# DMA transposes of the second layer norm moved from SyncE's queue to ScalarE's, with two more edits to ScalarE's order of work

## The chip, the cores and the metric

One Trainium2 chip, 8 cores, each running the same program on its own data. The time is that of the slowest core, in device microseconds (us). There is no traffic between cores; two cores hold the two halves of one sequence, and each is given the 32 rows ahead of its own half (the halo) by the host.

## The reference, cut to what matters

```python
x = x + attn(layernorm(x), w_lin)          # x: (4, 4096, 1024)
x = x + ffn(layernorm(x), weight, alpha, bias)

# attn: 16 heads of 64 channels, 31 taps
w  = softmax((h @ w_lin.T).reshape(B, T, 16, 31))      # over the 31 taps
out[t, head] = sum_k w[t, head, k] * h[t - 30 + k, head]

# ffn: weights quantized to -1, 0, 1 by 0.7 * mean(|w|)
out = h @ (ternary(weight) * alpha).T + bias
```

## The kernel before

A core has T = 2048 rows of C = 1024 channels, as 16 tiles of 128 rows in `xs`. Tiles 0 to 7 come in by four loads of two tiles each (two on SyncE's queue, two on ScalarE's); then ScalarE issues the ffn weight `wTf` (L403, 4 MB) and tiles 8 to 15 (L407, 4 MB). VectorE reduces |wTf| (L310) to the threshold; ScalarE and VectorE then make the ternary weight `wtern` in eight rounds (L448, L449, L327). After them VectorE takes the statistics of tiles 8 to 15 (L137, L138).

**First norm and projection.** ScalarE normalizes tile i (`xn1`, L423 for tiles 0 to 3, L506 for 4 to 15). After each four tiles, a window, it writes them to the DRAM buffer `xn1d` (L428, L511). SyncE reads each window back with eight DMA transposes (L207, 512 x 128 each) into `xn1T`. TensorE's `wproj_tile(i)` (L599) multiplies a transposed tile by `wlTb` into one of two PSUM buffers. ScalarE's `exp_act(i)` (L465) takes the exponential into `wpad`, VectorE's `norm_tile(i)` (L344 to L350) divides by the sum, and for each pair of tiles ScalarE's `stage_wr(b)` (L487, L491) writes the pair to the DRAM buffer `stage`. `wpad` holds two tiles, so `exp_act` of a pair waits until the write of the pair before has landed. In the loop over i (from L497) ScalarE alternates: normalize tile i, then `exp_act(i - 4)`, with `stage_wr` after each odd one. The second half's reciprocal deviations (L500, L502) are computed at i = 5.

**Banded weights.** `wet_xbar(b)` (L199, SyncE) is one large DMA transpose that reads the staged weights of a pair back as a banded matrix into one of three buffers: `wet` (two slots) and `wet3`. In SyncE's order the transposes of window q are followed by `wet_xbar(q)` for q = 0 to 2; `wet_xbar(3)` to `(7)` follow window 3, and wait for `agg` at 4(b - 2), that is for the matmuls that last read their buffer. `win_read(p)` (L480, ScalarE) loads the rows that the band needs into `wins`, five ahead and eleven more after the last `stage_wr`. TensorE's `agg_pair(i)` (L626) multiplies the two, after all 16 `wproj_tile`; VectorE adds the result to `xs` (L354) and takes statistics. From pair 2 on, `agg_pair` waits for that addition two pairs before, which VectorE does only after its last `norm_tile`.

**Second norm and ffn.** ScalarE normalizes window after window into one buffer `xn2r` (L556) and writes it to `xn2d` (L561); before the next window it waits for that write to land. SyncE reads each window back with eight DMA transposes (L221) into `xn2T`. TensorE works through the 16 tiles (L649 to L655), starting each window when its eight transposes have landed; tile i needs the PSUM buffers of tile i - 2 read. VectorE adds into `outst` (L391), which holds four tiles: tile i from 4 on waits for `od` at 16((i - 4)//2 + 1), that is for the output store of its slot. ScalarE issues the eight output stores (L570), after its four windows; each waits for its two tiles and for the store before.

Of the kernel before, what the change touches and what calls it, by code (L numbers as in the profile page):

```python
# [12 lines left out]
T = 2048  # L13
C = 1024
# [4 lines left out]
NT = 16  # L19
# [7 lines left out]
N_WB = NSUB // WET_BATCH  # L27
# [5 lines left out]
def build_nc(level=LVL_FULL, tap=None):  # L33
    nc = bass.Bass("TRN2", target_bir_lowering=False)

    x_d = nc.dram_tensor("x", [T, C], F32, kind="ExternalInput")
# [8 lines left out]
    xn2_d = nc.dram_tensor("xn2d", [T, C], BF16, kind="Internal")  # L45
# [19 lines left out]
    xs = al("xs", [128, NT * C], F32)  # L65
# [48 lines left out]
    sems = {}  # L114
# [51 lines left out]
    @block.sync  # L166
    def _(sync):
        sync.dma_start(halox[:], halo_d[:]).then_inc(sems["ldh"], 16)
        for q_ in (0, 2):
            sync.dma_start(  # L170
                bass.AP(xs, 2 * q_ * C, [[NT * C, 128], [C, 2], [1, C]]),
                bass.AP(x_d, 2 * q_ * 128 * C, [[C, 128], [128 * C, 2], [1, C]]),
            ).then_inc(xqs[q_], 16)

        if level >= 3:
            sync.wait_ge(sems["gz"], 1)
            sync.dma_start(bass.AP(xn1_d, 2080 * C, [[C, 64], [1, C]]),
                           wpad[0:64, 0:C]).then_inc(sems["stl"], 16)
            sync.dma_start(bass.AP(stage_d, 131136, [[BPITCH, 8], [P_SUB, 4], [1, 64]]),
                           bass.AP(wpad, 0, [[2 * WROW, 8], [64, 4], [1, 64]])).then_inc(sems["stl"], 16)  # L180
            sync.dma_start(bass.AP(stage_d, 4 * P_SUB, [[BPITCH, 8], [1, 1536]]),
                           wpad[0:8, 0:1536]).then_inc(sems["stl"], 16)

        def wet_xbar(b):
            sync.wait_ge(stgs[b], 32)
            if b <= 1:
                sync.wait_ge(sems["tern"], 8)
            if b == 2:
                sync.wait_ge(sems["tern"], 8)
                sync.wait_ge(x1ds[2], 16)  # L190
            if b >= 3 and level >= 4:
                sync.wait_ge(sems["agg"], 4 * (b - 2))
                sync.wait_ge(wetbs[b - 3], 16)
            src = bass.AP(stage_d, b * BPITCH, [[128, WET_ROWS_PAD], [1, 128]])
            if b % 3 == 2:
                dst = wet3[:, 0:WET_ROWS_PAD]
            else:
                dst = wet[:, (b % 3) * WET_ROWS_PAD:(b % 3 + 1) * WET_ROWS_PAD]
            sync.dma_start(dst, src, transpose=True).then_inc(wetbs[b], 16)  # L199

        if level >= 2:
            n_wb = (N_WB if level >= 4 else 1) if level >= 3 else 0
            for q_ in range(4):
                sync.wait_ge(x1ds[1 + q_], 16)
                for cc in range(8):
                    src_ = bass.AP(xn1_d, (32 + 512 * q_) * C + 128 * cc, [[C, 512], [1, 128]])
                    sync.dma_start(xn1T[:, cc * T + 512 * q_: cc * T + 512 * (q_ + 1)],  # L207
                                   src_, transpose=True).then_inc(x1ts[q_], 16)
                if q_ < 3 and q_ < n_wb:
                    wet_xbar(q_)  # L210
            for b in range(3 if n_wb > 3 else n_wb, n_wb):
                wet_xbar(b)

        if level >= 5:
            for w in range(4):
                if w == 0 and level >= 4:
                    sync.wait_ge(sems["agg"], 24)
                sync.wait_ge(x2ws[w], 16)
                for cc in range(8):
                    src = bass.AP(xn2_d, 512 * w * C + 128 * cc, [[C, 512], [1, 128]])  # L220
                    sync.dma_start(xn2T[:, cc * T + 512 * w: cc * T + 512 * (w + 1)],  # L221
                                   src, transpose=True).then_inc(xnts[w], 16)

# [171 lines left out]
    def _(scalar):  # L397
        for q_ in (1, 3):
# [2 lines left out]
                bass.AP(x_d, 2 * q_ * 128 * C, [[C, 128], [128 * C, 2], [1, C]]),  # L401
            ).then_inc(xqs[q_], 16)
        scalar.dma_start(  # L403
            bass.AP(wTf, 0, [[8 * C, 128], [C, 8], [1, C]]),
            bass.AP(wT_d, 0, [[C, 128], [128 * C, 8], [1, C]]),
        ).then_inc(sems["ldw"], 16)
        scalar.dma_start(  # L407
            bass.AP(xs, 8 * C, [[NT * C, 128], [C, 8], [1, C]]),
            bass.AP(x_d, 8 * 128 * C, [[C, 128], [128 * C, 8], [1, C]]),
        ).then_inc(sems["ldx2"], 16)  # L410
        scalar.wait_ge(sems["ln1s"], 1)
        scalar.activation(scr1[:, 0:9], scv1[:, 0:9], ACT.Ln, bias=cst[:, 0:1])
        scalar.drain()
# [81 lines left out]

        nextp = 0
        for i in range(4, NT):  # L497
            if i == 5:
                scalar.wait_ge(sems["ln1s"], 2)
                scalar.activation(scr1[:, 9:17], scv1[:, 9:17], ACT.Ln, bias=cst[:, 0:1])  # L500
                scalar.drain()
                scalar.activation(scr1[:, 9:17], scr1[:, 9:17], ACT.Exp, scale=cst[:, 1:2])  # L502
                scalar.drain().then_inc(sems["rinv1"], 1)
            if i == 8:
                scalar.wait_ge(sems["cols1"], 2)
            scalar.activation(xn1[:, i * C:(i + 1) * C], xs_t(i), ACT.Identity,  # L506
                              bias=scn1[:, i + 1:i + 2], scale=scr1[:, i + 1:i + 2]).then_inc(sems["xn1a"], 1)
            if level >= 2 and i % 4 == 3:
                w = i // 4
                scalar.drain()  # L510
                scalar.dma_start(  # L511
                    bass.AP(xn1_d, (32 + 512 * w) * C, [[C, 128], [128 * C, 4], [1, C]]),
                    bass.AP(xn1, 4 * w * C, [[NT * C, 128], [C, 4], [1, C]]),
                ).then_inc(x1ds[1 + w], 16)
            if level >= 2:
                j = i - 4
                exp_act(j)
                if level >= 3 and j % 2 == 1:
                    stage_wr(j // 2)
            if level >= 2 and i % 4 == 3:  # L520
                w = i // 4
                while nextp < 5 and 128 * nextp + 258 <= 32 + 512 * (w + 1):
                    win_read(nextp)
                    nextp += 1
        if level >= 2:
            exp_act(12)
            exp_act(13)
            if level >= 3:
                stage_wr(6)
            exp_act(14)  # L530
            exp_act(15)
            if level >= 3:
                stage_wr(7)
        if level >= 3:
            while nextp < 16:
                win_read(nextp)
# [2 lines left out]
        if level >= 5:  # L539
            scalar.wait_ge(sems["ln2s"], 1)  # L540
            scalar.activation(scr2[:, 0:8], scv2[:, 0:8], ACT.Ln, bias=cst[:, 0:1])
            scalar.drain()
            scalar.activation(scr2[:, 0:8], scr2[:, 0:8], ACT.Exp, scale=cst[:, 1:2])
            scalar.drain().then_inc(sems["rinv2"], 1)
            scalar.wait_ge(sems["cols2"], 1)
            for i in range(NT):
                if i == 8:
                    scalar.wait_ge(sems["ln2s"], 2)
                    scalar.activation(scr2[:, 8:16], scv2[:, 8:16], ACT.Ln, bias=cst[:, 0:1])
                    scalar.drain()  # L550
                    scalar.activation(scr2[:, 8:16], scr2[:, 8:16], ACT.Exp, scale=cst[:, 1:2])
                    scalar.drain().then_inc(sems["rinv2"], 1)
                    scalar.wait_ge(sems["cols2"], 2)
                if i >= 4:
                    scalar.wait_ge(x2ws[i // 4 - 1], 16)
                scalar.activation(xn2r[:, (i % 4) * C:(i % 4 + 1) * C], xs_t(i), ACT.Identity,  # L556
                                  bias=scn2[:, i:i + 1], scale=scr2[:, i:i + 1]).then_inc(sems["xn2a"], 1)
                if i % 4 == 3:
                    w_ = i // 4
                    scalar.drain()  # L560
                    scalar.dma_start(  # L561
                        bass.AP(xn2_d, 4 * w_ * 128 * C, [[C, 128], [128 * C, 4], [1, C]]),
                        bass.AP(xn2r, 0, [[4 * C, 128], [C, 4], [1, C]]),
                    ).then_inc(x2ws[w_], 16)
            if level >= 6:
                for w in range(8):
                    scalar.wait_ge(sems["outs"], 4 * (w + 1))
                    if w > 0:
                        scalar.wait_ge(sems["od"], 16 * w)
                    scalar.dma_start(  # L570
                        bass.AP(out_d, 2 * w * 128 * C, [[C, 128], [128 * C, 2], [1, C]]),
                        bass.AP(outst, ((2 * w) % 4) * C, [[4 * C, 128], [C, 2], [1, C]]),
                    ).then_inc(sems["od"], 16)
# [116 lines left out]
```

## Time and profile before

| | us |
|---|---|
| time of the kernel before, median of 2 | 414.78 (414.2 to 415.35) |
| time of the profiled execution | 417.7 |
| its span on the slowest core (core 7) | 416.1 |
| spans of the eight cores | 408.1 to 416.1 |
| busy on core 7: PE / DVE / ACT | 163.5 / 132.5 / 71.3 |

All times below are of core 7 and count from the start of its span. "ACTq" and "SPq" are the queues (sequencers) of ScalarE and SyncE, which issue their instructions in order; a row with such a name and a DMA is the time its issue took, not the transfer. A timeline merges like instructions; the number behind x counts them.

### The profile page before, as it was taken

To read this page: it belongs to the slowest core of one execution; us is meant where nothing else is said; L and a number is where in the kernel's file an instruction comes from. 1 tells how busy PE (TensorE), PEld (TensorE's weight loads), DVE (VectorE), ACT (ScalarE), POOL (GpSimd) and SP (SyncE) were. 2 spreads that over 40 slices of the span, in tenths; PEclk is the share of its full clock that TensorE was granted. 3 is DMA by queue.
4 is the path that set the end of the run, shared out by engine and by line. 5 is a ranking of instruction groups with operands and counts; after the bars stand their busy time and mean duration, and the time that the engine had idled before them with its cause. 6 is when DMAs were issued, how large, how long until landed. Compare 5 with 4: busy or idle time off the path is not lost.

```text
span 416.1 us, 2982 instructions; the slowest of 8 cores (408.1 to 416.1 us)
## 1 busy us (share of the span) xinstructions
PE 163.5 (39%) x940; PEld 93.0 (22%) x940; DVE 132.5 (32%) x250; ACT 71.3 (17%) x78; POOL 5.8 (1%) x8
## 2 busy tenths in 40 slices
PE   0000304313000530080049586029660049999990
PEld 0000001100000210030016485029660013433330
DVE  1462921582300023032003778007462003232321
ACT  0007067511210113023000100000004544000000
POOL 5000000000000000000000000000000000000000
PEclk9999855655555575575558555555555559999995
DMA  7999954005599946546724899999901678994422
GB/s 212 279 251 288 339 123 52 1 0 101 92 222 267 176 102 190 115 100 172 181 50 96 174 214 117 166 146 113 246 0 41 188 179 171 308 213 159 158 101 102
DMA packets 85544, 64.53 MB, mean 155 GB/s; under 512 B 69008, under 2 KB 70032, under 8 KB 85528
## 3 DMA queue, kind: packets, MB, share of 16 engines
q10 hardware_dynamic: 15728, 44.11, 37.5%
q1 hardware_dynamic: 68696, 19.21, 29.4%
q0 software_dynamic: 1104, 1.02, 1.8%
q8 instruction: 7, 0.11, 0.1%
q14 instruction: 9, 0.07, 0.1%
HBM read 23.14 MB, written 25.40 MB: 117 GB/s over the span
## 4 chain that ended last, share of the span: by engine, by line
DMA 27%; PE 24%; SPq 23%; DVE 9%; ACT 6%; issue 3%; DVEq 2%; ACTq 2%; POOLq 1%
SPq L199 11%; SPq L207 10%; DMA wlTb<-wlT 8%; DMA stage<-wpad 7%; DMA xn1d<-xn 4%; PE ps_wp L599 4%; PE ps_ff L649 4%; DMA wet<-stage 4%; PE ps_ff L651 4%; PE ps_wp L649 4%; PE ps_wp L651 3%; PE ps_at L626 3%; SPq L221 2%; DMA xn1T<-xn1d 2%; ACT wet L449 2%
## 5 line engine op out<-in xcount | busy, mean ns | idle before, releaser
L599 PE MATMUL ps_wp<-wlTb,xn1T 128*128 128x496 bf16 x128 | 40.6, 492 | 128.4 <-DMA xn1T<-xn1d 111.6
L626 PE MATMUL ps_at<-wins,wet 128*64 128x64 bf16 x512 | 51.2, 306 | 35.3 <-DMA wet<-stage 28.7
L626 PEld LDWEIGHTS ps_at<-wins,wet 128*64 128x64 bf16 x512 | 50.5, 216 | 36.2 <-issue 36.2
L599 PEld LDWEIGHTS ps_wp<-wlTb,xn1T 128*128 128x128 bf16 x128 | 15.0, 121 | 153.6 <-issue 147.3
L344 DVE TENSOR_REDUCE sumc<-wpad 128x16 f32<-128x496 bf16 x16 | 10.7, 669 | 113.2 <-ACT wpad L465 113.0
L649 PE MATMUL ps_ff<-wtern,xn2T 128*128 128x512 bf16 x64 | 25.6, 400 | 28.2 <-DMA xn2T<-xn2d 28.2
L354 DVE TENSOR_TENSOR xs<-ps_at,xs 128x1024 f32<-128x1024 f32 x16 | 19.6, 1222 | 35.2 <-PE ps_at L626 35.2
L137 DVE BATCH_NORM_STATS2 statsw<-xs 128x6 f32<-128x512 f32 x32 | 22.0, 687 | 16.5 <-DMA xs<-x 15.1
L465 ACT ACTIVATE wpad<-ps_wp,cstb 128x496 bf16<-128x496 f32 x16 | 10.7, 673 | 93.0 <-PE ps_wp L599 65.2
L556 ACT ACTIVATE xn2r<-xs,scn,scr 128x1024 bf16<-128x1024 f32 x16 | 18.5, 1230 | 41.0 <-DVEq L377 26.9
L651 PE MATMUL ps_ff<-wtern,xn2T 128*128 128x512 bf16 x64 | 25.5, 399 | 0.0
L649 PE MATMUL ps_wp<-wtern,xn2T 128*128 128x512 bf16 x64 | 24.3, 380 | 0.0
L651 PE MATMUL ps_wp<-wtern,xn2T 128*128 128x512 bf16 x64 | 24.3, 379 | 0.0
L138 DVE BATCH_NORM_STATS2 statsw<-xs 128x6 f32<-128x512 f32 x32 | 21.6, 676 | 0.0
L391 DVE TENSOR_TENSOR outst<-ps_ff,xs 128x512 f32<-128x512 f32 x16 | 10.3, 686 | 33.5 <-PE ps_ff L653 30.3
L582 PE MATMUL ps_wp<-wet,onesbc 128*1 128x496 bf16 x8 | 3.5, 611 | 42.3 <-DVEq L307 42.3
L506 ACT ACTIVATE xn<-xs,scn,scr 128x1024 bf16<-128x1024 f32 x12 | 14.8, 1235 | 22.8 <-issue 22.7
L391 DVE TENSOR_TENSOR outst<-ps_wp,xs 128x512 f32<-128x512 f32 x16 | 10.3, 686 | 22.1 <-PE ps_wp L653 22.1
L649 PEld LDWEIGHTS ps_ff<-wtern,xn2T 128*128 128x128 bf16 x64 | 6.5, 102 | 38.7 <-issue 32.7
L327 DVE TENSOR_TENSOR wtern<-wet 128x1024 bf16<-128x1024 bf16 x8 | 5.5, 692 | 19.4 <-ACT wet L449 19.4
L350 DVE TENSOR_TENSOR wpad<-wpad,recc 128x496 bf16<-128x496 bf16 x16 | 10.8, 677 | 1.6 <-issue 0.4
L582 PEld LDWEIGHTS ps_wp<-wet,onesbc 128*1 128x1 bf16 x8 | 0.9, 114 | 44.0 <-issue 44.0
(83 smaller groups left out, 98.4 us busy)
## 6 DMA issues: line engine op xcount, KB each, us to landing
stage<-wpad ACTq DMA_DIRECT2D x16, 512.2 KB, 6.2
wins<-xn1d ACTq DMA_DIRECT2D x16, 512.0 KB, 15.6
out<-outst ACTq DMA_DIRECT2D x8, 1024.0 KB, 4.7
wTf<-wT ACTq DMA_DIRECT2D x1, 4096.0 KB, 39.5
xs<-x ACTq DMA_DIRECT2D x1, 4096.0 KB, 50.4
xn2d<-xn2r ACTq DMA_DIRECT2D x4, 1024.0 KB, 5.4
xn1d<-xn ACTq DMA_DIRECT2D x3, 1024.0 KB, 5.1
xs<-x ACTq DMA_DIRECT2D x2, 1024.0 KB, 11.4
```

Source lines behind the costliest of these rows:

```text
L137: vector.bn_stats(statsw[p, slot * 12: slot * 12 + 6], src_half1)
L138: vector.bn_stats(statsw[p, slot * 12 + 6: slot * 12 + 12], src_half2)
L199: sync.dma_start(dst, src, transpose=True).then_inc(wetbs[b], 16)
L207: sync.dma_start(xn1T[:, cc * T + 512 * q_: cc * T + 512 * (q_ + 1)], src_, transpose=True).then_inc(x1ts[q_], 16)
L354: vector.tensor_tensor(xs_t(i), ps_at[i % 2][:], xs_t(i), ALU.add).then_inc(sems["x1"], 1)
L391: vector.tensor_tensor(outst[:, (i % 4) * C + hf * 512:(i % 4) * C + hf * 512 + 512], fb[hf][:], xs[:, i * C + hf * 512: i * C + hf * 512 ...
L506: scalar.activation(xn1[:, i * C:(i + 1) * C], xs_t(i), ACT.Identity, bias=scn1[:, i + 1:i + 2], scale=scr1[:, i + 1:i + 2]).then_inc(sems ...
L556: scalar.activation(xn2r[:, (i % 4) * C:(i % 4 + 1) * C], xs_t(i), ACT.Identity, bias=scn2[:, i:i + 1], scale=scr2[:, i:i + 1]).then_inc(s ...
L599: mm = tensor.matmul(pw[:, 0:F], xn1T[:, cc * T + i * 128:cc * T + (i + 1) * 128], wlTb[:, cc * F:(cc + 1) * F], start=(cc == 0), stop=(cc ...
L626: mm = tensor.matmul(pa[64 * jj:64 * jj + 64, h * R:(h + 1) * R], lhsT, rhs, start=True, stop=True)
L649: tensor.matmul(fb[0][:], lhs, wtern[:, cc * C:cc * C + 512], start=(cc == 0), stop=False)
L651: tensor.matmul(fb[1][:], lhs, wtern[:, cc * C + 512:cc * C + 1024], start=(cc == 0), stop=False)
```

## The change

Four edits, all in the order in which instructions are issued. No arithmetic changes.

1. ScalarE issues the load of tiles 8 to 15 ahead of the load of `wTf`.
2. The second half's reciprocal deviations are computed at i = 8 and no longer at i = 5.
3. `exp_act` and `stage_wr` leave the loop over i and follow it: ScalarE first normalizes and writes all of tiles 4 to 15 (with `win_read(0)` to `(4)` after the window of tiles 4 to 7), and then runs `exp_act(0)` to `exp_act(15)` with `stage_wr` after each odd one.
4. The 32 transposes of the second norm leave SyncE. ScalarE issues them after its four windows and ahead of the output stores. Ahead of the first it waits for `agg`, for all eight `wet_xbar` and for the last window of `xn1T`.

```diff
# SyncE
-        if level >= 5:
-            for w in range(4):
-                if w == 0 and level >= 4:
-                    sync.wait_ge(sems["agg"], 24)
-                sync.wait_ge(x2ws[w], 16)
-                for cc in range(8):
-                    src = bass.AP(xn2_d, 512 * w * C + 128 * cc, [[C, 512], [1, 128]])
-                    sync.dma_start(xn2T[:, cc * T + 512 * w: cc * T + 512 * (w + 1)],
-                                   src, transpose=True).then_inc(xnts[w], 16)
# ScalarE
         scalar.dma_start(
+            bass.AP(xs, 8 * C, [[NT * C, 128], [C, 8], [1, C]]),
+            bass.AP(x_d, 8 * 128 * C, [[C, 128], [128 * C, 8], [1, C]]),
+        ).then_inc(sems["ldx2"], 16)
+        scalar.dma_start(
             bass.AP(wTf, 0, [[8 * C, 128], [C, 8], [1, C]]),
             bass.AP(wT_d, 0, [[C, 128], [128 * C, 8], [1, C]]),
         ).then_inc(sems["ldw"], 16)
-        scalar.dma_start(
-            bass.AP(xs, 8 * C, [[NT * C, 128], [C, 8], [1, C]]),
-            bass.AP(x_d, 8 * 128 * C, [[C, 128], [128 * C, 8], [1, C]]),
-        ).then_inc(sems["ldx2"], 16)
...
         for i in range(4, NT):
-            if i == 5:
+            if i == 8:
                 scalar.wait_ge(sems["ln1s"], 2)
...
-            if i == 8:
                 scalar.wait_ge(sems["cols1"], 2)
...
-            if level >= 2:
-                j = i - 4
-                exp_act(j)
-                if level >= 3 and j % 2 == 1:
-                    stage_wr(j // 2)
-            if level >= 2 and i % 4 == 3:
-                w = i // 4
                 while nextp < 5 and 128 * nextp + 258 <= 32 + 512 * (w + 1):
                     win_read(nextp)
                     nextp += 1
         if level >= 2:
-            exp_act(12)
-            exp_act(13)
-            if level >= 3:
-                stage_wr(6)
-            exp_act(14)
-            exp_act(15)
-            if level >= 3:
-                stage_wr(7)
+            for j in range(NT):
+                exp_act(j)
+                if level >= 3 and j % 2 == 1:
+                    stage_wr(j // 2)
...
+            for w in range(4):
+                if w == 0:
+                    if level >= 4:
+                        scalar.wait_ge(sems["agg"], 24)
+                        for b_ in range(N_WB):
+                            scalar.wait_ge(wetbs[b_], 16)
+                    scalar.wait_ge(x1ts[3], 128)
+                scalar.wait_ge(x2ws[w], 16)
+                for cc in range(8):
+                    src = bass.AP(xn2_d, 512 * w * C + 128 * cc, [[C, 512], [1, 128]])
+                    scalar.dma_start(xn2T[:, cc * T + 512 * w: cc * T + 512 * (w + 1)],
+                                     src, transpose=True).then_inc(xnts[w], 16)
             if level >= 6:
                 for w in range(8):
                     scalar.wait_ge(sems["outs"], 4 * (w + 1))
```

## Rows read from the trace of the kernel before

**Rows 1.** The page's part 4, the chain that ended last, shares by engine.

```profile
DMA 27%; PE 24%; SPq 23%; DVE 9%; ACT 6%; issue 3%; DVEq 2%; ACTq 2%; POOLq 1%
```

**Rows 2.** Timeline of SyncE's queue: start, length (us), line, operation.

```profile
55.80 10.09 SPq L207 DMA_TRANSPOSE xn1T<-xn1d  x8
107.73 5.11 SPq L199 DMA_TRANSPOSE wet<-stage  x1
118.96 19.60 SPq L207 DMA_TRANSPOSE xn1T<-xn1d  x8
...
324.78 49.51 SPq L221 DMA_TRANSPOSE xn2T<-xn2d  x32
```

**Rows 3.** Timeline of TensorE, 60 to 320 us: start, length, operation, [idle before, releaser].

```profile
68.54 5.75 PE L599 MATMUL ps_wp<-wlTb,xn1T 128*128 128x496 bf16 x16 [13.72 <-DMA xn1T<-xn1d]
...
140.25 9.08 PE L599 MATMUL ps_wp<-wlTb,xn1T 128*128 128x496 bf16 x32 [42.21 <-DMA xn1T<-xn1d]
...
278.17 12.39 PE L626 MATMUL ps_at<-wins,wet 128*64 128x64 bf16 x128 [22.14 <-DMA wet<-stage]
```

**Rows 4.** The page's part 6, DMA issues: KB each, median us from issue to landing.

```profile
out<-outst ACTq DMA_DIRECT2D x8, 1024.0 KB, 4.7
wTf<-wT ACTq DMA_DIRECT2D x1, 4096.0 KB, 39.5
xs<-x ACTq DMA_DIRECT2D x1, 4096.0 KB, 50.4
...
xn1d<-wins ACTq DMA_DIRECT2D x1, 1024.0 KB, 14.6
```

**Rows 5.** Timeline of ScalarE and its queue, 2 to 240 us.

```profile
2.60 8.65 ACTq L407 DMA_DIRECT2D xs<-x  x1
...
91.85 0.30 ACT L500 ACTIVATE scr<-scv,cst 128x8 f32<-128x8 f32 x1 [10.89 <-DVEq L334]
...
149.15 0.62 ACTq L487 DMA_DIRECT2D stage<-wpad  x1
...
161.16 0.62 ACTq L487 DMA_DIRECT2D stage<-wpad  x1
...
223.27 0.60 ACTq L487 DMA_DIRECT2D stage<-wpad  x1
...
230.01 1.24 ACT L465 ACTIVATE wpad<-ps_wp,cstb 128x496 bf16<-128x496 f32 x2 [8.66 <-DMA stage<-wpad]
234.26 0.64 ACTq L487 DMA_DIRECT2D stage<-wpad  x1
```

**Rows 6.** The chain in order of time: start, length, what.

```profile
42.33 1.22 DVE redt L310
...
97.25 10.35 DMA stage<-wpad
...
223.90 5.96 DMA stage<-wpad
...
327.20 1.23 SPq L221
328.48 1.23 SPq L221
...
405.56 0.33 PE ps_wp L653
```

**Rows 7.** Timeline of ScalarE and its queue, from 315 us.

```profile
315.77 4.63 ACT L556 ACTIVATE xn2r<-xs,scn,scr 128x1024 bf16<-128x1024 f32 x4 [26.86 <-DVEq L377]
...
324.79 4.63 ACT L556 ACTIVATE xn2r<-xs,scn,scr 128x1024 bf16<-128x1024 f32 x4 [4.39 <-DMA xn2d<-xn2r]
```

**Rows 8.** TensorE's first matmul of the ffn, timeline.

```profile
338.44 0.59 PE L649 MATMUL ps_ff<-wtern,xn2T 128*128 128x512 bf16 x1 [28.24 <-DMA xn2T<-xn2d]
```

**Rows 9.** Stretches of time; last three columns: granted clock, DMA share, GB/s.

```profile
206.00:212.00 6.00, 0.00 (x0) 0.00 (x0) 0.00 (x0) 0.00 (x0) 0.00 (x0) 0.50 0.54 106
...
340.00:350.00 10.00, 10.00 (x39) 3.73 (x38) 2.58 (x4) 4.64 (x4) 0.00 (x0) 0.86 0.79 188
```

## The prediction

> **What bounds the kernel now.** I read the chain first, by engine: DMA and SyncE's queue hold half of it [rows 1], so this kernel is set by the order in which transfers are issued and land. Then the queues' timelines. SyncE has three parts: windows of the first norm from 55.8 us, each tied to ScalarE's writes; the `wet` transposes; and the 32 transposes from 324.78 [rows 2]. TensorE shows what each holds up: it waits 42.2 us for window 1, and 22.1 us for `wet` at 278.17 [rows 3]. On ScalarE a stage write comes every 234.26 - 223.27 = 11.0 us where nothing else is in the way [rows 5], as exponential, two normalizations and the landing of the write (5.96 us in the chain, [rows 6]) follow each other. From 338.44 on TensorE works without a gap to 405.9 [rows 6, 8], and 416.1 - 405.9 = 10.2 us remain. So the edits act on two stretches: the front, up to the last stage write at 234.26, which paces everything to the second norm, and the tail from 315.77, where the second norm begins [rows 7].
>
> **Edit 1, the loads.** The load of tiles 8 to 15 landed at 2.60 + 50.4 = 53.0, `wTf`, issued half a microsecond earlier, at about 41.6 [rows 4, 5]. Both are 4 MB, so with the order turned `wTf` should land at 53.0. VectorE's reduction began at 42.33 [rows 6] and would begin at 53.1: 10.8 us later. The threshold, the ternary weight and the second statistics follow it in order, and so the second reciprocal moves from 91.85 [rows 5] to 102.6. That the other load comes early helps nobody, as its statistics stand behind the ternary weight on VectorE. Bounds: 0 (if landings did not follow issue order) and 10.8. I take 10.8: the write of window 0, issued after both loads, took 14.6 us to land [rows 4], until SyncE read it at 55.80 [rows 2], just behind the second of them.
>
> **Edits 2 and 3, the front.** With nothing to wait for in between, ScalarE normalizes tiles 8 to 15 in two runs of 4.63 us (the length of such a run in [rows 7]) with a drain and a write after each: from 103.4 to about 113.8. Then come `exp_act(0)` and (1), and the first stage write at 113.8 + 4.2 = 118.0 (4.2 from 230.01 to 234.26, [rows 5]). In the kernel before its landing began at 97.25 [rows 6], so at first it is later. Its second half is issued 0.7 later and lands 6 to 10.35 us after that [rows 6]; I take 8.5: 127.2. SyncE then issues `wet_xbar(0)`, 5.1 us [rows 2], and window 1 from 132.3. A window took 68.54 - 55.80 = 12.7 us from first issue to TensorE with nothing beside it, and 140.25 - 118.96 = 21.3 with reads of `wins`, a stage write and `wet` beside it [rows 2, 3]. Now the reads of `wins` are over (issued near 100, under the second statistics), so I take 14.5: 146.8, 6.5 us later than before. Stage write 2 follows 149.15 - 140.25 = 8.9 later [rows 3, 5]: 155.7.
>
> From here the gain comes. Windows 2 and 3 have long been written, so SyncE goes on to them without waiting for ScalarE. Window 2, behind `wet_xbar(1)`, should be ready near 162, where write 2 lands at about 163, and window 3 near 181, where tile 12 wants it near 200. So five more stage writes follow at 11.0 us, with 0.2 for contention: the last at 155.7 + 5 x 11.2 = 211.7, against 234.26. The front gains 22.5 us. Its bounds, from the same rows: all at the short end (6; 12.7; 11.0) gives 206.4, a gain of 28; all at the long end (10.35; 21.3; and 12.0, from 149.15 to 161.16) gives 224, a gain of 10.
>
> What is late next: `agg_pair(2)` needs VectorE's additions, which follow its last normalization, and `wet_xbar(4)`, whose landing ends the 22.1 us wait, follows pairs 2 and 3. It keeps its distance to the last stage write. A little is lost on TensorE, whose last projection tiles now come singly after idle time; I give 0.5 us. The aggregation and so the start of the second norm come 22 us earlier: 315.77 - 22.
>
> **Edit 4, the tail,** in times of the trace of before (22 is taken off at the end). A window of the second norm took 324.79 - 315.77 = 9.0 us [rows 7]. Without transposes beside its writes the four write issues end near 315.77 + 3 x 9.0 + 4.7 + 0.4 = 347.9, and with a dozen waits that are already met the first transpose is issued at 348.5, where it was at 324.78. Nothing forces that: window 0 has landed at 324.7, its transposes only stand behind three more windows on ScalarE. An issue comes every 328.48 - 327.20 = 1.28 us [rows 6], 32 take 40.5; with the last write beside the first of them I add 1.5: the queue is free at 390.5. Bounds: 40.5 and the 49.5 that they held SyncE [rows 2].
>
> The output stores now stand behind these 32. TensorE gets window 0 near 362 and runs tiles 0 to 5, but VectorE may write tile 4 into `outst` only when the first store has landed, and tile 6 needs tile 4's PSUM. The store is issued at 390.5 and lands 4.7 later by [rows 4]; I take 5.2, and 1.4 for VectorE: TensorE goes on at 397.1. By then it has been idle for some 15 us. The granted clock after such a wait is the lower one (1.2 GHz), as the 0.86 of 340 to 350 shows, which begins in it [rows 9]; I add 2.2. Ten tiles remain; all 16 took 405.9 - 338.4 = 67.5, less that 2.2 is 4.08 each: 40.9. TensorE ends at 440.2 and the span 10.2 later at 450.4. Against 416.1 the tail costs 34.3 us.
>
> The Trainium skill (DMA: Bandwidth & Descriptors, Queues, rings and completion order) says that each issuing sequencer has one ring per DMA engine, consumed in order. By it the first store would also wait for the data of the last transposes, now in its own ring, and land up to 2.7 us later (68.54 - 65.89, from the last issue of a window to TensorE, [rows 2, 3]), near 429; the landing behind both loads agrees with it. My sum has 0.5 of that.
>
> **Sum.** Span 416.1 - 22 + 34.3 = 428.4. The profiled execution took 1.6 us more than its span and stands at 417.7 where the median is 414.78, a factor of 0.993: (428.4 + 1.6) x 0.993 = 427.0 us. Of that, 3% above the median, the measurement can tell: below about 2%, or 8.3 us, it can't be told from no change.
>
> **Rivals.**
> *The issue on ScalarE's queue is quicker (not slower).* Place: the 32 issues. Only 0.54 of the DMA engines was busy while transposes alone ran [rows 9], so the issue, not the transfer, sets the 1.28 us, and if it fell to the transfer's share, 0.7 to 0.8, the tail would lose some 15 us: 412. It decides from 1.15 us on (each 0.1 is 3.2 us). Against it: plain DMAs of one kind show no quicker issue on ScalarE. 0.13.
> *The turned loads cost nothing.* Then the front gains 33: 416, no change. Against it the landings above. 0.12.
> *Windows, `wet` and stage writes crowd each other.* All queued back to back, they run at the long end throughout: gain 10, 439. For it: the 21.3 us window. 0.15.
> *Moving the transposes is free (faster).* ScalarE would be held no longer than by its own stores, the stores would not be late and TensorE would start as before after the norm: the tail costs nothing, and 22 us of front remain: (394.1 + 1.6) x 0.993 = 393. Against it: 32 issues held SyncE for 49.5 us, and nothing on a queue passes what stands before it. 0.04. The Trainium skill (DMA: Bandwidth & Descriptors, Issuing engines are not separate DMA queues) holds that the time an issue takes is usually small relative to the DMA. The trace disagrees: 1.28 us per issue, one after the other.
>
> **How the numbers follow.** The forecast holds 0.56. Its range, from the bounds of front and tail taken half, is 421 to 434; about 0.03 of it lies under 423. The range of all is 415 to 438: it takes in the turned loads, half of the crowding and half of the quicker issue, and leaves out 0.17. Faster: 0.04 + 0.01 of the quicker issue. Same: 0.12 + 0.12 + 0.03 = 0.27. Slower: 0.53 + 0.15 = 0.68.
>
> **What would show it.** `wTf` lands near 53 and L500 starts near 102.6. Windows 1, 2 and 3 follow each other on SyncE with no wait for `xn1d` of more than a few us. The last stage write is near 212; earlier than 206 or later than 224 says that the front is wrong. The second norm starts near 294. ScalarE issues 32 transposes in 40 to 43 us, TensorE has one gap of 10 to 20 us between tiles 5 and 6, with the clock at 1.2 GHz after it, and that gap ends right after the first output store lands. No such gap, or 32 issues in under 37 us, proves the tail wrong.

## The result and the profile after

| | us |
|---|---|
| kernel before, median of 10 | 415.52 (414.01 to 418.66) |
| changed kernel, median of 11 | 439.1 (435.35 to 449.98) |
| ratio | 1.0536 (95%: 1.0500 to 1.0571) |
| profiled execution of the changed kernel | 438.6, span 436.8 (core 2) |

The change makes the kernel slower by 5.4%, 22 us of 415.5. Forecast were 427.0 within 415 to 438, and slower. The medians count every execution, also those in which one die ran at a lower clock; the ratios leave these out, and 1.0536 of 415.5 is 437.8. The direction holds and so does the cost of the tail, but the front gained far less than forecast, and the loss is nearly twice the forecast one. The result lies at the very edge of the range (437.8 by the ratio, 439.1 by the median). The page of the changed kernel, part 4, the chain by engine (answers to [rows 1]), and part 6 (answers to [rows 4]):

```profile
DMA 29%; PE 14%; ACTq 14%; SPq 14%; ACT 10%; DVE 8%; issue 3%; DVEq 3%; another core or an unknown queue 3%; POOLq 1%
...
out<-outst ACTq DMA_DIRECT2D x8, 1024.0 KB, 4.1
xs<-x ACTq DMA_DIRECT2D x1, 4096.0 KB, 41.0
wTf<-wT ACTq DMA_DIRECT2D x1, 4096.0 KB, 51.8
```

SyncE's queue gave up share and ScalarE's went from 2% to 14%: that is where the transposes stand now. The two 4 MB loads exchanged their landings, as they should when one queue is served in order. ScalarE's timeline (answers to [rows 5, 7]):

```profile
2.63 8.55 ACTq L399 DMA_DIRECT2D wTf<-wT  x1
...
96.58 8.39 ACTq L472 DMA_DIRECT2D wins<-xn1d  x5
105.08 0.30 ACT L492 ACTIVATE scr<-scv,cst 128x8 f32<-128x8 f32 x1 [9.09 <-issue]
...
116.61 1.24 ACT L457 ACTIVATE wpad<-ps_wp,cstb 128x496 bf16<-128x496 f32 x2 [0.67 <-issue]
120.88 0.72 ACTq L479 DMA_DIRECT2D stage<-wpad  x1
...
163.10 0.60 ACTq L479 DMA_DIRECT2D stage<-wpad  x1
...
224.93 0.62 ACTq L479 DMA_DIRECT2D stage<-wpad  x1
...
300.64 4.63 ACT L536 ACTIVATE xn2r<-xs,scn,scr 128x1024 bf16<-128x1024 f32 x4 [26.88 <-DVEq L369]
...
334.93 43.08 ACTq L555 DMA_TRANSPOSE xn2T<-xn2d  x32
378.10 50.32 ACTq L562 DMA_DIRECT2D out<-outst  x8
```

`wTf` lands at 2.63 + 51.8 = 54.4. The last stage write comes at 224.93 (234.26 on the slowest core before) and the second norm starts at 300.64 (315.77): the front gained 15.1 us between the slowest cores. From there to the end it is 436.8 - 300.6 = 136.2 us instead of 100.3: the tail costs 35.9, and 35.9 - 15.1 = 20.8 is the difference of the spans, but for rounding. VectorE's timeline shows the gap in the ffn:

```profile
366.94 1.29 DVE L383 TENSOR_TENSOR outst<-ps_wp,xs 128x512 f32<-128x512 f32 x2 [2.80 <-PE ps_wp L645]
382.67 1.29 DVE L383 TENSOR_TENSOR outst<-ps_ff,xs 128x512 f32<-128x512 f32 x2 [14.45 <-DMA out<-outst]
383.88 1.28 DVE L383 TENSOR_TENSOR outst<-ps_wp,xs 128x512 f32<-128x512 f32 x2
```

The addition of tile 3 is followed by 14.45 us of waiting that the landing of an output store ends, and that store was issued at 378.10, the moment the 32 transposes were through. TensorE, which needs tile 4's PSUM buffer for tile 6, stood still for 8.88 us of that:

```profile
384.11 0.59 PE L641 MATMUL ps_ff<-wtern,xn2T 128*128 128x512 bf16 x1 [8.88 <-DVE outst L383]
```

The stretches behind it (last three columns: granted clock, DMA share, GB/s) show the clock at 1.2 GHz, half of 2.4, in the wait and for part of the restart at 384.11:

```profile
373.00:384.00 11.00, 2.18 (x9) 0.70 (x8) 1.33 (x3) 0.00 (x0) 0.00 (x0) 0.68 0.59 171
384.00:390.00 6.00, 5.89 (x20) 2.12 (x21) 1.38 (x3) 0.00 (x0) 0.00 (x0) 0.72 0.77 307
390.00:400.00 10.00, 9.95 (x45) 4.05 (x45) 3.64 (x6) 0.00 (x0) 0.00 (x0) 1.00 0.29 111
```

One core can mislead: core 7, on which the prediction was built, was the latest of the eight to reach the second norm. So I read the same rows on all cores of each kernel. Means over eight cores, in us; "pace" is the mean interval between stage writes 2 and 7, "tail" runs from the second norm to the end of the span. The lower eight kernels are the experiments below. The kernel before took 410.7 us beside the first four of them, 409.9 beside the others, and 415.5 beside the changed kernel, so the experiments are compared with each other first. The expected times of the first five experiments (no_swap to stores_sp) start from the 415.5.

| kernel | first round of the ternary weight | stage write 2 | stage write 7 | pace | second norm | tail |
|---|---|---|---|---|---|---|
| before | 54.4 | 147.0 | 232.7 | 17.1 | 309.2 | 102.9 |
| changed | 66.9 | 158.2 | 220.4 | 12.4 | 297.2 | 136.4 |
| no_swap | 53.7 | 143.9 | 205.5 | 12.3 | 278.8 | 135.9 |
| front_only | 53.9 | 144.4 | 205.8 | 12.3 | 279.2 | 100.9 |
| tail_only | 53.7 | 145.0 | 231.2 | 17.2 | 302.8 | 135.4 |
| swap_only | 65.1 | 155.0 | 239.8 | 17.0 | 311.8 | 100.3 |
| stores_sp | 64.8 | 155.4 | 215.2 | 12.0 | 286.6 | 124.5 |
| windows_first | 53.6 | 135.9 | 201.5 | 13.1 | 273.6 | 100.5 |
| two_pairs | 53.1 | 120.8 | 165.0 | 8.8 | 248.8 | 99.9 |
| third_write | 65.4 | 162.1 | 245.2 | 16.6 | 321.8 | 136.0 |

By the means, the front gained 12.0 and the tail cost 33.5. The stretches, too, differ from one group of measurements to the other: up to the second norm tail_only has the order of the kernel before, and reaches it at 302.8 against 309.2.

### The profile page after: what moved, and what is told of

The parts are those of the page before. It is cut to its first block, busy times and chain, and to the rows that moved or that the text cites. A ratio compares the mean times of both kernels' runs of the same rounds, so it can differ in the third digit from the quotient of the medians.

```text
span 436.8 us, 2985 instructions; the slowest of 8 cores (428.2 to 436.8 us)
## 1 busy us (share of the span) xinstructions
PE 164.6 (38%) x934; PEld 93.3 (21%) x940; DVE 132.0 (30%) x250; ACT 70.5 (16%) x78; POOL 5.8 (1%) x8
## 4 chain that ended last, share of the span: by engine, by line
DMA 29%; PE 14%; ACTq 14%; SPq 14%; ACT 10%; DVE 8%; issue 3%; DVEq 3%; another core or an unknown queue 3%; POOLq 1%
SPq L199 11%; DMA stage<-wpad 10%; ACTq L555 10%; DMA wlTb<-wlT 8%; DMA wet<-stage 3%; DMA xn2d<-xn2r 3%; PE ps_at L618 3%; ACT xn L497 3%; SPq L207 3%; ACT xn2r L536 2%; PE ps_ff L643 2%; PE ps_ff L641 2%; ACT wet L440 2%; PE ps_wp L641 2%
## 5 line engine op out<-in xcount | busy, mean ns | idle before, releaser
L643 PE MATMUL ps_ff<-wtern,xn2T 128*128 128x512 bf16 x64 | 26.6, 416 | 53.7 <-DMA xn2T<-xn2d 53.5
L346 DVE TENSOR_TENSOR xs<-ps_at,xs 128x1024 f32<-128x1024 f32 x16 | 19.6, 1223 | 29.4 <-PE ps_at L618 29.4
L641 PE MATMUL ps_wp<-wtern,xn2T 128*128 128x512 bf16 x62 | 23.6, 380 | 0.0
L497 ACT ACTIVATE xn<-xs,scn,scr 128x1024 bf16<-128x1024 f32 x12 | 13.9, 1228 | 0.9 <-issue 0.5
L302 DVE TENSOR_REDUCE redt<-wTf 128x1 f32<-128x1024 f32 x8 | 9.1, 1213 | 12.4 <-DMA wTf<-wT 12.4
L342 DVE TENSOR_TENSOR wpad<-wpad,recc 128x496 bf16<-128x496 bf16 x16 | 10.8, 676 | 1.6 <-issue 0.4
## 6 DMA issues: line engine op xcount, KB each, us to landing
wins<-xn1d ACTq DMA_DIRECT2D x16, 512.0 KB, 11.1
wTf<-wT ACTq DMA_DIRECT2D x1, 4096.0 KB, 51.8
xs<-x ACTq DMA_DIRECT2D x2, 1024.0 KB, 11.3
```

What stands on the lines that cost most here:

```text
L346: vector.tensor_tensor(xs_t(i), ps_at[i % 2][:], xs_t(i), ALU.add).then_inc(sems["x1"], 1)
L641: tensor.matmul(fb[0][:], lhs, wtern[:, cc * C:cc * C + 512], start=(cc == 0), stop=False)
L643: tensor.matmul(fb[1][:], lhs, wtern[:, cc * C + 512:cc * C + 1024], start=(cc == 0), stop=False)
```

## The experiments

**no_swap.** The two big loads back in their old order.

```diff
         scalar.dma_start(
-            bass.AP(xs, 8 * C, [[NT * C, 128], [C, 8], [1, C]]),
-            bass.AP(x_d, 8 * 128 * C, [[C, 128], [128 * C, 8], [1, C]]),
-        ).then_inc(sems["ldx2"], 16)
-        scalar.dma_start(
             bass.AP(wTf, 0, [[8 * C, 128], [C, 8], [1, C]]),
             bass.AP(wT_d, 0, [[C, 128], [128 * C, 8], [1, C]]),
         ).then_inc(sems["ldw"], 16)
+        scalar.dma_start(
+            bass.AP(xs, 8 * C, [[NT * C, 128], [C, 8], [1, C]]),
+            bass.AP(x_d, 8 * 128 * C, [[C, 128], [128 * C, 8], [1, C]]),
+        ).then_inc(sems["ldx2"], 16)
```

> The changed kernel with the two 4 MB loads back in their old order (edits 2, 3 and 4 stay). Theory A (each edit's term adds): wTf lands near 42 instead of 54, the second reciprocal starts near 94 instead of 104, the last stage write and the second norm come 11 to 12 us earlier, and the time is 425 to 428 us. Rival B (the load is hidden, the front is held by the crowding of windows, wet transposes and stage writes): no more than 3 us earlier, 434 to 438.

Measured: ratio 1.0249 (1.0173 to 1.0324), 421.0 us beside 410.7 of the kernel before. Against the 1.0536 of the changed kernel that is 0.0287, some 12 us. Of 415.5 the ratio makes 425.9. Theory A holds, B falls. The timeline of ScalarE on its slowest core (core 2):

```profile
84.05 6.25 ACTq L472 DMA_DIRECT2D wins<-xn1d  x5
91.52 0.30 ACT L492 ACTIVATE scr<-scv,cst 128x8 f32<-128x8 f32 x1 [8.06 <-DVEq L326]
```

Here the second reciprocal waits for VectorE's statistics (DVEq), while in the changed kernel "issue" ended its wait: the reads of `wins` in front of it, which wait for a write of `xn1d` to land, held ScalarE for 8.39 us and ended last. By the table that cost little: the ternary weight starts 12.5 us later than before, the reciprocal, at 103.9 on the mean against 91.0, 12.9.

**front_only.** The kernel before with edits 2 and 3: the loads and the last transposes as they were.

```diff
         for i in range(4, NT):
-            if i == 5:
+            if i == 8:
                 scalar.wait_ge(sems["ln1s"], 2)
...
-                exp_act(j)
...
+            for j in range(NT):
+                exp_act(j)
+                if level >= 3 and j % 2 == 1:
+                    stage_wr(j // 2)
```

> The kernel before with edits 2 and 3 alone (all normalization ahead of the exponentials). Theory A: the front gains its 12 us (mean over the cores) and the 11 to 12 us that the turned loads took, so 390 to 394 us, faster by 5 to 6%. Rival B (the new order itself gains only 12): 401 to 405. The tail from the second norm to the end stays at 100 to 107 us in both.

Measured: ratio 0.9344 (0.9267 to 0.9421), which is 383.8 of 410.7 us, faster by 27 (the median of all four executions is 388.2). That is 6.6%, a little more than theory A's 5 to 6%; rival B falls. Against tail_only, measured beside it, whose front is that of the kernel before, the second norm begins 302.8 - 279.2 = 23.6 us earlier, as A has it. The trace is less kind to the forecast's own terms: the last stage write is at 205.8, where the forecast without its load term has 211.7 - 10.8 = 200.9, though stage write 2 is at 144.4 against 144.9. All of that miss is in the pace.

**tail_only.** The kernel before with edit 4.

```diff
 # SyncE
-                sync.wait_ge(x2ws[w], 16)
...
-                    sync.dma_start(xn2T[:, cc * T + 512 * w: cc * T + 512 * (w + 1)],
-                                   src, transpose=True).then_inc(xnts[w], 16)
 # ScalarE, after its four windows
+                scalar.wait_ge(x2ws[w], 16)
...
+                    scalar.dma_start(xn2T[:, cc * T + 512 * w: cc * T + 512 * (w + 1)],
+                                     src, transpose=True).then_inc(xnts[w], 16)
```

> The kernel before with edit 4 alone (the 32 transposes on ScalarE's queue ahead of the stores). Theory A: the front is untouched, the stretch from the second norm to the end grows from some 103 to 136 us, time 447 to 451. Rival C (part of the 33 us comes from the front's new timing): the stretch grows by less than 28, time below 443.

Measured: ratio 1.0823 (1.0756 to 1.0890), 445.9 us, a little under the expected, as the kernel before took 410.7 here and not 415.5 (1.0823 of 415.5 is 449.7). The tail is 135.4 against 100.3 in swap_only, measured beside it: 35.1 us, and no_swap less front_only gives 35.0. Theory A holds, C falls. ScalarE's timeline on the slowest core (core 4):

```profile
337.85 4.63 ACT L547 ACTIVATE xn2r<-xs,scn,scr 128x1024 bf16<-128x1024 f32 x4 [4.50 <-DMA xn2d<-xn2r]
342.55 0.38 ACTq L552 DMA_DIRECT2D xn2d<-xn2r  x1
343.86 43.37 ACTq L566 DMA_TRANSPOSE xn2T<-xn2d  x32
387.31 50.18 ACTq L573 DMA_DIRECT2D out<-outst  x8
```

The same picture in a kernel whose front is untouched: last window, 43.4 us of issues, and only then the stores.

**swap_only.** The kernel before with edit 1, the diff of no_swap the other way round.

> The kernel before with edit 1 alone (tiles 8 to 15 loaded ahead of wTf). Theory A: everything from the ternary weight on moves by 11 to 12 us, 425 to 428. Rival B (hidden): 414 to 418, since the first half's windows pace the old order.

Measured: ratio 1.0229 (1.0150 to 1.0307), 421.4 us. Theory A by mechanism; the size is 9.4 us by the ratio, under the expected 11 to 12. Against tail_only, measured beside it, whose front is that of the kernel before, the ternary weight begins 11.4 us later and the last stage write comes 8.6 later. So the old order hides two or three us of a late weight, and the rest goes through.

Stretches of time add, so the changes of the ratios are to be added: front_only, tail_only and swap_only give 1 - 0.0656 + 0.0823 + 0.0229 = 1.0396, against 1.0536 for all of them; front and tail alone give 1.0167, where no_swap has 1.0249. In the traces the stretches add up well (the second norm at 279.2 and 278.8 with and without edit 4, the tail 35 longer), so I see no mechanism between front and tail. Each ratio is uncertain by 0.7 to 0.8%, a sum of three by some 1.3%; the 0.8% left over for two edits lies within that, and the 1.4% for three at its edge, and stays open.

**stores_sp.** The changed kernel with the output stores on SyncE.

```diff
 # ScalarE, after the transposes
-                for w in range(8):
-                    scalar.wait_ge(sems["outs"], 4 * (w + 1))
...
-                    scalar.dma_start(
-                        bass.AP(out_d, 2 * w * 128 * C, [[C, 128], [128 * C, 2], [1, C]]),
...
 # SyncE, after wet_xbar(7)
+                for w in range(8):
+                    sync.wait_ge(sems["outs"], 4 * (w + 1))
...
+                    sync.dma_start(
+                        bass.AP(out_d, 2 * w * 128 * C, [[C, 128], [128 * C, 2], [1, C]]),
...
```

> The changed kernel with the eight output stores issued by SyncE, whose queue is empty by then; the 32 transposes stay on ScalarE. Theory A (a part of the tail's 33 us is the stores standing behind the transposes): TensorE's gap between tiles 5 and 6 is gone, the stretch from the second norm to the end is 34.3 + 13.6 + 67.5 + 10.2 = 125.6 us instead of 136, the time 425 to 428 us. Rival D (the stores only hide behind the late transposes): the gap moves to other windows and the time stays within 4 us of 437.

Measured: ratio 1.0261 (1.0188 to 1.0334), 419.7 us; against 1.0536 that is 0.0275, 11 us. The tail is 124.5 (expected 125.6). Theory A holds, D falls: 12 us of the tail's 33.5 are the stores behind the transposes. The rest fits the late start of the transposes: on the mean the first is issued 33.4 us after the second norm begins, where it is 9.1 in windows_first, measured beside it, 24 later, and the tail is 124.5 against 100.5. That reading rests on the traces; no run issued each window's transposes right behind its window. ScalarE's and VectorE's timelines on core 2:

```profile
324.84 47.20 ACTq L565 DMA_TRANSPOSE xn2T<-xn2d  x32
```

```profile
355.77 1.29 DVE L393 TENSOR_TENSOR outst<-ps_wp,xs 128x512 f32<-128x512 f32 x2 [2.80 <-PE ps_wp L646]
359.93 1.29 DVE L393 TENSOR_TENSOR outst<-ps_ff,xs 128x512 f32<-128x512 f32 x2 [2.87 <-PE ps_ff L646]
```

The additions of tiles 3 and 4 now follow each other 4.16 us apart, in the middle of the issues; nothing waits for a store.

**windows_first.** front_only, with windows 1 to 3 ahead of the `wet` transposes on SyncE.

```diff
             for q_ in range(4):
                 sync.wait_ge(x1ds[1 + q_], 16)
...
-                if q_ < 3 and q_ < n_wb:
-                    wet_xbar(q_)
-            for b in range(3 if n_wb > 3 else n_wb, n_wb):
+            for b in range(n_wb):
                 wet_xbar(b)
```

> Edits 2 and 3 alone, and SyncE issues the transposes of windows 1 to 3 ahead of the wet transposes 0 to 2. Theory E (the 25 us between stage writes 1 and 2 are window 1 standing behind wet_xbar(0), and the slow writes after it are windows and wet transposes beside them): that interval falls from 25 to 12 us, all seven are 11 to 13 us, the last stage write comes near 190 instead of 206, the time is 371 to 376 us. Rival F (the DMA engines are full in that stretch, so the order doesn't matter): last stage write at 200 or later, time 383 to 390.

Measured: ratio 0.9236 (0.9185 to 0.9286), 381.8 us: between the two ranges. The last stage write at 201.5 is in rival F's. Neither theory came out whole. The mean intervals between the eight stage writes were 12.6, 25.3, 13.0, 13.2, 11.7, 11.6, 12.0 in front_only and are 16.0, 13.6, 17.2, 13.8, 11.3, 11.6, 11.8 here. The 25 us gap went, as E has it, so window 1 did stand behind `wet_xbar(0)`; but the other intervals of that stretch grew by 8.2 in sum, against the 11.7 won. Window 1, too, took 23.2 us on the mean from its first issue to its last landing, where it was 15.5. It looks as if the transfers beside a write lengthen it and putting them elsewhere mostly moves that cost; no run took them away.

**two_pairs.** windows_first with a second pair of slots for `wpad`, in memory that is free once windows 1 and 2 are written; GpSimd zeroes it.

```diff
+    wpadb = nc.alloc_sbuf_tensor_at("wpadb", [128, 2 * WROW], BF16, offset=ra + 8256)
...
-            if i >= 2 and level >= 3:
-                scalar.wait_ge(stgs[i // 2 - 1], 32)
+            if i >= 4 and level >= 3:
+                scalar.wait_ge(stgs[i // 2 - 2], 32)
+            if i == 2:
+                scalar.wait_ge(sems["gz2"], 1)
...
-            outap = bass.AP(wpad, off, [[2 * WROW, 128], [128, H], [1, K]])
+            outap = bass.AP(wpad if (i // 2) % 2 == 0 else wpadb, off, [[2 * WROW, 128], [128, H], [1, K]])
```

> As windows_first, with a second pair of wpad slots, so that the exponentials of a pair no longer wait for the stage write of the pair before. Theory G (the 11 to 12.4 us between stage writes are the chain exponential, normalization, landing): the interval falls to 6 to 8 us, the last stage write comes near 160 to 168, the time is 343 to 355 us. Rival F (the DMA engines are full): intervals of 10 us or more and a time above 365.

Measured: ratio 0.8838 (0.8781 to 0.8896), 361.5 us, the fastest kernel of this study. The last stage write comes at 165.0 on the mean, as G has it; the mean of all seven intervals is 8.4 us, a little over its range, as TensorE's tiles now wait for windows again. ScalarE's timeline on the slowest core (core 0):

```profile
143.65 0.61 ACTq L496 DMA_DIRECT2D stage<-wpadb  x1
144.29 0.63 ACTq L500 DMA_DIRECT2D stage<-wpadb  x1
154.70 0.68 ACT L473 ACTIVATE wpad<-ps_wp,cstb 128x496 bf16<-128x496 f32 x1 [14.07 <-PE ps_wp L596]
156.54 0.67 ACT L473 ACTIVATE wpad<-ps_wp,cstb 128x496 bf16<-128x496 f32 x1 [1.16 <-PE ps_wp L596]
159.13 0.60 ACTq L496 DMA_DIRECT2D stage<-wpad  x1
...
165.16 0.64 ACTq L496 DMA_DIRECT2D stage<-wpadb  x1
```

Where nothing else is late, stage writes follow after 6.0 us (159.13 to 165.16); the 14 us wait is for projections, and so for a window. So the 11 us chain through `wpad` was what set the pace. The time is 361.5, over the expected 355: of the 36 us that the last stage write came earlier than in windows_first, the stretch from there to the second norm gave back 12 (83.8 us, where it was 72.1).

**third_write.** The changed kernel with one more DMA of 0.5 MB behind each pair's two, into unused DRAM.

```diff
             ).then_inc(stgs[b], 16)
+            scalar.dma_start(
+                bass.AP(stage_d, N_WB * BPITCH + 65536, [[2 * WROW, 64], [WROW, 2], [1, WROW]]),
+                bass.AP(wpad, 64 * 2 * WROW, [[2 * WROW, 64], [WROW, 2], [1, WROW]]),
+            ).then_inc(stgs[b], 16)
...
-                scalar.wait_ge(stgs[i // 2 - 1], 32)
+                scalar.wait_ge(stgs[i // 2 - 1], 48)
```

> The changed kernel in which every pair is followed by a third DMA of 0.5 MB from the same wpad rows into an unused stretch of DRAM, and the next pair's exponentials wait for it too. Theory H (the pace of the exponentials is the landing of 1 MB, so bytes and not a fixed delay): the mean interval between stage writes 2 and 7 grows from 12.4 to 14.5 to 16 us, 0.65 of it the issue; the last stage write moves from 220 to 234 to 242, the time is 450 to 460 us. Rival I (a fixed delay per write and the slow windows set it): the interval grows by 0.65 to 1 us, the last stage write by 5 to 7, the time is 441 to 445.

Measured: ratio 1.1370 (1.1273 to 1.1466), 465.9 us. The pace grew to 16.6 us and the last stage write came at 245.2. Rival I falls. Theory H has the right sign; its upper ends, 16 us, 242 and 460, were all passed. What passed them is mainly the last interval, 19.6 us on the mean; the four before it are 17.3, 16.2, 15.4 and 14.7, a mean of 15.9 against 12.5 for the same four of the changed kernel. ScalarE's timeline on its slowest core (core 7), in that last interval:

```profile
230.42 0.60 ACTq L479 DMA_DIRECT2D stage<-wpad  x1
231.05 0.61 ACTq L483 DMA_DIRECT2D stage<-wpad  x1
231.69 2.04 ACTq L487 DMA_DIRECT2D stage<-wpad  x1
246.04 1.24 ACT L457 ACTIVATE wpad<-ps_wp,cstb 128x496 bf16<-128x496 f32 x2 [18.65 <-DMA stage<-wpad]
```

The third issue took 2.04 us where the first two took 0.6, and so in every pair of this core (1.96 to 2.04). H had 0.65 for it. From the end of a pair's last issue to the next exponential the same four intervals grew by only some 1.1 us (7.0 to 8.1), so most of what the third write cost there is its issue. From the third issue to the exponential it was 14.3 us here, and 9.2 to 11.5 on the mean in the four intervals before; why the last one is longer stays open.

**The pace, read from the traces.** In the last three intervals of the changed kernel, no_swap, front_only, windows_first and stores_sp hardly any window stands beside the writes. I took each time from the issue of a pair's second write to the next exponential, 120 in all, and the distance to the nearest such issue of the neighbouring core (0 with 1, 2 with 3 and so on), both counted from their own span's start. Within 1.5 us of the neighbour's, 18 of them, it took 8.15 us on the mean (7.34 to 9.08); at 2.5 us and more, 75, it took 6.42. Two rows of the changed kernel, the first exponential on core 0, 7.84 us after an issue at 197.98, whose neighbour issued 1.4 us away, then on core 3, 6.03 us after an issue at 195.90, whose neighbour was 5.1 away:

```profile
197.98 0.63 ACTq L483 DMA_DIRECT2D stage<-wpad  x1
205.82 1.24 ACT L457 ACTIVATE wpad<-ps_wp,cstb 128x496 bf16<-128x496 f32 x2 [11.49 <-DMA stage<-wpad]
```

```profile
195.90 0.61 ACTq L483 DMA_DIRECT2D stage<-wpad  x1
201.93 1.24 ACT L457 ACTIVATE wpad<-ps_wp,cstb 128x496 bf16<-128x496 f32 x2 [9.68 <-DMA stage<-wpad]
```

With any of the six other cores in the neighbour's place, the same two groups differ by no more than 0.5 us, where it is 1.7 with the neighbour. This is a correlation still: no run moved one core against the other, and that two cores start together was assumed.

## Why the prediction was right, and where its size was wrong

**Edit 1: right, a little short.** 10.8 us was forecast for the start of the ternary weight; 12.5 was measured (54.4 to 66.9) and 11.1 to 11.4 among the experiments (stores_sp against no_swap, swap_only against tail_only). `wTf` landed at 54.4, not 53.0. The forecast's own sum was short as well: the reduction began 0.7 after the landing (41.6, 42.33), so a landing at 53.0 gives 53.7 and not 53.1, 11.4 us later and not 10.8. swap_only and no_swap show that the delay goes through to the end (9.4 and 12 us). The rival that it is hidden is gone.

**Edits 2 and 3: right in kind, too large.** The first stage write was forecast at 118.0 and came at 119.7 on the mean, write 2 was forecast at 155.7 and came at 158.2. On the slowest core write 2 came at 163.10: there `wet_xbar(0)` held SyncE for 8.28 us where 5.1 was forecast, and window 1 took 16.5 where 14.5 was. Windows 1, 2 and 3 did follow each other on SyncE, without a wait for the writes of `xn1d` (the 1.9 us before `wet_xbar(2)` are a wait for a stage write); its timeline (answers to [rows 2]):

```profile
129.50 8.28 SPq L199 DMA_TRANSPOSE wet<-stage  x1
137.88 12.90 SPq L207 DMA_TRANSPOSE xn1T<-xn1d  x8
150.93 4.88 SPq L199 DMA_TRANSPOSE wet<-stage  x1
155.91 14.06 SPq L207 DMA_TRANSPOSE xn1T<-xn1d  x8
171.84 8.24 SPq L199 DMA_TRANSPOSE wet<-stage  x1
180.18 13.65 SPq L207 DMA_TRANSPOSE xn1T<-xn1d  x8
221.19 63.34 SPq L199 DMA_TRANSPOSE wet<-stage  x5
```

and TensorE's first tile of window 1:

```profile
154.33 8.96 PE L591 MATMUL ps_wp<-wlTb,xn1T 128*128 128x496 bf16 x32 [31.61 <-DMA xn1T<-xn1d]
```

The step that failed is "five more stage writes follow at 11.0 us, with 0.2 for contention". The mean intervals were 12.8, 13.8, 11.9, 11.6 and 12.0: 62.1 us and not 56, a pace of 12.4, above even the 12.0 of the forecast's long end. The forecast's own sign for a wrong front, a last stage write later than 224, was met on the slowest core (224.93). The first two of the five intervals have windows and `wet` transposes beside them, which is the third rival, crowding, in part. Its 439 us is near the result and its front gain of 10 nearer to the measured 12.0 than the forecast's 22 is; but it wanted window 1 to take 21.3 us, and it took 154.33 - 137.88 = 16.5. In windows_first this part of the cost moved with the transfers and did not go away, which fits sharing of the DMA engines. The last three intervals are longer where the neighbouring core writes at about the same moment, a correlation. The 11.0 us came from the best interval of one core: on all eight, the last interval of the kernel before was 10.9 to 12.4.

The second error is the core. The forecast took its gain from core 7, whose second norm began at 315.77 when the mean was 309.2. Front gains were 22 forecast, 15.1 between slowest cores, 12.0 between means. Without edit 1 the order of work gained 231.2 - 205.5 = 25.7 us at the last stage write (tail_only against no_swap); the forecast's 22.5 + 10.8 is 33.3, which is 7.6 too much: 5.6 is the pace, some 3 the core, and write 2, a microsecond earlier than forecast there (143.9 against 144.9), gives 1 back. With all edits the last stage write was forecast 22.5 us earlier and came 12.3 earlier between the means: of the 10.2 between them 6.2 are the pace, 2.5 write 2 (1.7 of it the load) and 1.6 the core, but for rounding. Of the 8.4 us by which the span missed 428.4, the front makes 6.9 and the tail 1.6. The forecast's narrower band, 421 to 434, was missed; the outer range, opened to 438 for the rivals, just reaches the result, which owes something to luck.

**Edit 4: right to 2 us.** 34.3 us were forecast; 35.9 between the slowest cores, 33.5 between means, 35.0 and 35.1 in the two pairs among the first four experiments. The transposes came 34.3 us after the start of the second norm (32.7 forecast) and held the queue for 43.1 (42.0 forecast, of which 40.5 for the issues, though 32 x 1.28 is 41.0). One sign was not met: TensorE's gap before tile 6 was 8.88 us, not 10 to 20. The forecast's own terms give no 15 us either: from 362 on, six tiles of 4.08 and 2.2 end at 388.7, 8.4 before 397.1. This slip did not enter the sum. An issue came every 1.32 us on ScalarE, against 1.28 on SyncE, as the chain of the changed kernel shows:

```profile
336.86 1.29 ACTq L555
...
338.18 1.29 ACTq L555
```

The list of its DMAs has the median from issue to landing (last number):

```profile
xn2T<-xn2d ACTq DMA_TRANSPOSE x32, 3.5
```

The first store landed 4.5 us after its issue, where the median of all eight is 4.1. The forecast gave 0.5 to the rule of the Trainium skill (DMA: Bandwidth & Descriptors, Queues, rings and completion order) that a ring is consumed in order, and up to 2.7 by the rule; here at most 0.4 us of it can be seen. On the loads the rule held: of two 4 MB loads on one queue, the first issued landed first, in both orders. The Trainium skill (DMA: Bandwidth & Descriptors, Issuing engines are not separate DMA queues) holds that the time an issue takes is usually small relative to the DMA. These transposes are not the usual case: 1.32 us per issue stand against 3.5 us from issue to landing, and 32 issues one after the other took 43.1 us.

**The rivals.** The issues were not quicker on ScalarE's queue (1.32 us). The turned loads were not free. Moving the transposes was not free: tail_only cost 8%. Crowding holds in part, as above.

## What to carry to other kernels

Moving DMAs to another engine's queue is priced by what stands ahead of them and behind them there. Here 32 transposes went behind four windows of work, three of which the first of them did not need (22 to 24 us, by the traces), and ahead of stores that free a buffer (12 us, by stores_sp). A reordering that lengthens one engine's run of work ahead of time can pay well (27 us here), but the stage that then sets the pace will run more closely packed; take its pace from all cores and with the transfers beside it, not from its quietest interval. And read the front of a kernel on every core before taking a gain from the slowest one.

## What the runs showed of the hardware that was not expected

- Writes of 1 MB to DRAM (two of 0.5 MB) took 8.15 us from the second issue to the exponential that waits for them when the neighbouring core issued its own within 1.5 us, and 6.42 when it was 2.5 us or more away (18 and 75 cases; a correlation, which no other pairing of cores shows).
- A third write of 0.5 MB behind two of the same size cost 4.2 us per pair on the mean of five intervals (3.4 without the long last one), and its own issue was three times as long as theirs (2.04 against 0.6 us).
- The kernel before took 415.5 us beside the changed kernel and 409.9 to 410.7 beside the experiments, 1.4% apart.
